# All gathers of the routed rows ahead of the scatters, maxima split as soon as they are there, first rows of a batch loaded in two halves

**Profile.** One profiled execution on the slowest core, in us unless ns is written; L12 is line 12 of the kernel. 1 busy time (PEld: TensorE's weight loads), 2 busy tenths in 40 slices (PEclk: granted clock), 3 DMA queues, 4 the chain that ended last, 5 costly groups with the idle time before them and its releaser, 6 DMA issues.

```text
span 798.4 us, 16034 instructions
## 1 busy us (share of the span) xinstructions
PE 635.7 (80%) x5663; PEld 432.7 (54%) x5663; DVE 511.3 (64%) x1206; ACT 381.7 (48%) x808; POOL 164.7 (21%) x272
## 2 busy tenths in 40 slices
PE   4887599899976669375799999976999999858673
PEld 2565145455555669263567767653455555547572
DVE  7486767777747435785767767456677778564344
ACT  2556056666742434165255555643366667614331
POOL 5205500000003553113000000008200000025432
PEclk9999599999995989698999999987799999959897
DMA  3175834222010110207723330008734320021104
GB/s 84 3 237 142 198 85 87 61 61 62 2 54 24 36 36 28 63 1 188 202 62 74 85 85 4 3 0 204 186 80 91 73 62 2 2 66 41 34 24 126
DMA packets 54437, 59.09 MB, mean 74 GB/s; under 512 B 10200, under 2 KB 46968, under 8 KB 50904
## 3 DMA queue, kind: packets, MB, share of 16 engines
q1 hardware_dynamic: 51000, 52.56, 26.8%
q0 software_dynamic: 2496, 5.12, 2.1%
q10 hardware_dynamic: 864, 0.39, 0.2%
HBM read 38.92 MB, written 18.74 MB: 72 GB/s over the span
## 4 chain that ended last, share of the span: by engine, by line
PE 51%; DMA 17%; DVE 15%; issue 7%; ACT 6%; SPq 1%; POOL 1%; ACTq 1%; DVEq 0%; POOLq 0%; PEldq 0%; another core or an unknown queue 0%
DMA QS<-MT 11%; PE bank L457 8%; PE bank L501 7%; PE bank L473 7%; PE bank L942 6%; PE bank L953 5%; DVE MN L637 3%; DMA PR<-hat_rows,GIDS 2%; DMA KS<-k_parts 2%; DVE HAT L269 1%; PE bank L485 1%; PE bank L308 1%; PE bank L530 1%; PE bank L477 1%; DVE ST L232 1%
## 5 line engine op out<-in xcount | busy, mean ns | idle before, releaser
L637 DVE TENSOR_REDUCE MN<-bank 128x2 f32<-128x512 f32 x384 | 258.0, 690 | 117.5 <-PE bank L457 71.1
L581 ACT ACTIVATE PR<-bank 128x512 f32<-128x512 f32 (+1 forms) x384 | 211.7, 564 | 160.1 <-PE bank L473 95.7
L457 PE MATMUL bank<-KS,QS 126*128 126x256 bf16 (+1 forms) x768 | 157.1, 279 | 13.6 <-DMA KS<-k_parts 7.1
L473 PE MATMUL bank<-QS,KS 128*128 128x256 bf16 (+1 forms) x768 | 146.9, 265 | 22.0 <-DMA QS<-MT 20.7
L501 PE MATMUL bank<-PR,VP 128*32 128x256 f32 (+1 forms) x1536 | 115.2, 373 | 0.7 <-ACT PR L581 0.7
L457 PEld LDWEIGHTS bank<-KS,QS 126*128 126x128 bf16 x768 | 66.0, 104 | 78.3 <-DVE MN L637 39.4
L473 PEld LDWEIGHTS bank<-QS,KS 128*128 128x128 bf16 x768 | 71.9, 98 | 44.9 <-DMA QS<-MT 25.8
L721 POOL COPY VP<-V 128x64 f32<-128x64 f32 x96 | 22.1, 236 | 353.0 <-PE bank L501 353.0
L1102 DVE TENSOR_TENSOR PR<-bank,B1C 128x512 f32<-128x512 f32 x46 | 31.8, 691 | 57.9 <-PE bank L942 43.0
L953 PE MATMUL bank<-W,PR 128*128 x368 | 55.9, 300 | 11.7 <-ACT PR L976 11.7
L942 PE MATMUL bank<-PR 128*128 128x128 f32 x368 | 57.6, 308 | 2.9 <-ACT PR L972 1.6
(11 more groups left out here) (239 smaller groups left out, 888.3 us busy)
## 6 DMA issues: line engine op xcount, KB each, us to landing
QS<-q_parts SPq DMA_DIRECT2D x72, 192.0 KB
KS<-k_parts SPq DMA_DIRECT2D x72, 192.0 KB
q_parts<-QP SPq DMA_DIRECT2D x24, 192.0 KB, 5.5
k_parts<-KP SPq DMA_DIRECT2D x9, 384.0 KB, 5.7
q_parts<-QP SPq DMA_DIRECT2D x24, 128.0 KB, 5.0
W<-in_w SPq DMA_DIRECT2D x1, 2048.0 KB, 13.4
hat_rows<-HAT SPq DMA_DIRECT2D x8, 256.0 KB, 3.0
XT<-moe_out SPq DMA_DIRECT2D x8, 256.0 KB, 3.6
```

The source lines that it names most:

```text
L457: last = pe.matmul(d, QS[0:SHIFT, bass.ds(slot_of(b) + n * S + qt * P, P)], KS[0:SHIFT, bass.ds(slot_of(b) + n * S, w)], start=True, stop= ...
L473: last = pe.matmul(d, KS[:, bass.ds(slot_of(b) + n * S + kt * P, P)], QS[:, bass.ds(slot_of(b) + n * S + lo, S - lo)], start=True, stop=no ...
L581: act.activation(PR[:, (n % 8) * CH:(n % 8) * CH + w], bank[2 + n % 2][:, 0:w], ACT.Exp, scale=HEAD_SCALE).then_inc(s["exped"], 1)
L637: dve.tensor_reduce(out=o, in_=bank[n % 2][:, :].rearrange("p (t k) -> p t k", k=S), axis=AX_X, op=ALU.max, negate=True).then_inc(s["maxed ...
```

**Timings so far.**

| what | value |
|---|---|
| time, median of 3 | 804.1 us (797.97 to 805.84) |
| profiled execution | 800.12 us, span 798.4 us |
| busy: TensorE, VectorE, ScalarE, GpSimd | 80%, 64%, 48%, 21% of the span |
| mean granted TensorE clock | 0.908 of full speed |
| chain that ended last, by engine | TensorE 51%, DMA 17%, VectorE 15%, issue 7%, ScalarE 6% |
| of it the small DMA that writes the maxima (QS<-MT) | 11% |
| of it the gathers (PR<-hat_rows) and the loads of keys (KS<-k_parts) | 2% each |

**Reference program.**

```python
def _L0_ffn_ref(x, ...):                         # x is (8, 256, 128)
    hn = _layernorm(x, ln1_g, ln1_b)
    q, k, v = heads(hn @ wq + bq), heads(hn @ wk + bk), heads(hn @ wv + bv)
    attn = softmax(einsum('bhqd,bhkd->bhqk', q, k) / sqrt(D))
    x = x + (merge(einsum('bhqk,bhkd->bhqd', attn, v)) @ wo + bo)
    hn2 = _layernorm(x, ln2_g, ln2_b).reshape(-1, h)
    idx = argmax(hn2 @ gate_w + gate_b, axis=-1)  # one expert of 8 per token
    mid = relu(einsum('th,ehf->etf', hn2, w1) + b1[:, None, :])
    y = einsum('etf,efh->eth', mid, w2) + b2[:, None, :]
    return x + y[idx, arange(hn2.shape[0])].reshape(b, s, h)

x = x + _L0_attn_a_ref(_layernorm(x), ...)
x = x + _L0_ffn_ref(_layernorm(x), ...)
x = x + _L0_attn_b_ref(_layernorm(x), ...)        # causal, 16 heads of 8
x = x + _L0_ffn_ref(_layernorm(x), ...)
```

**Modification.** In the expert stage GpSimd issues all 16 gathers, each into a buffer of its own in V, before the first scatter; results have eight buffers instead of four, and six products of 512 columns replace eight of 256 ahead of the first tile. In the attention core the high and low parts are made right after the eighth maximum of each half, their transposes and the copy with its DMA come one or two heads earlier, and the second half's copy comes after head 1 of the next batch instead of head 3. The rows of batch 0 are loaded in two halves of eight heads, and these loads are issued before the stores of batch 1. The remaining hunks pass the counter of the expert stage instead of the semaphores.

```diff
@@ -21,8 +21,7 @@
 FC = F // P
 NR = NT + E - 1
 SHIFT = P - 2
-NX = 8
-NY = 4
+NY = 8
 E1 = E + 1
 WARM = 16
 DENSE = 12
@@ -163,9 +162,9 @@
         KW, KK = PR[:, 5 * CH:6 * CH], PR[:, 6 * CH:7 * CH]
         TWS = PR[:, 0:7 * P]
 
-        XS, XST, YS, W1S, MIDT = ([PR[:, o + i * w:o + (i + 1) * w] for i in range(n)]
-                                  for o, w, n in ((0, P, NX), (NX * P, P, 2), ((NX + 2) * P, P, NY),
-                                                  ((NX + 8) * P, F, 2), ((NX + 16) * P, F, 2)))
+        XST, YS, W1S, MIDT = ([PR[:, o + i * w:o + (i + 1) * w] for i in range(n)]
+                              for o, w, n in ((0, P, 2), (2 * P, P, NY), ((NY + 2) * P, F, 2), ((NY + 10) * P, F, 2)))
+        XS = [V[:, i * P:(i + 1) * P] for i in range(NT)]
         XALL = HAT
 
         SLOT1 = QP[:, 0:NT * P]
@@ -184,7 +183,7 @@
         norm_names = "var std hat xt_ps xt "
         parts_names = " qa ka r2 q_done parts0 parts0b parts1 parts2 parts3"
         pa = sems("a", norm_names + "q_ps k_ps v_ps q_ev k_ev v_ev b1_ps scored maxed exped pt_ps pt o_ps done")
-        core_names = ("qk_in0 qk_in1 qk_in2 scored maxed m_hi m_lo m_t m_out shift0 shift1 st exped pv v_padded raw0 raw1 selected "
+        core_names = ("qk_half qk_in0 qk_in1 qk_in2 scored maxed m_hi m_lo m_t m_out shift0 shift1 st exped pv v_padded raw0 raw1 selected "
                       "inverted normed turned o_t projected added")
         ffn_names = ("v_var v_std v_hat v_xt_ps v_xt logits hot below prefix experts taus "
                      "tile1 slot1 sums gids pair1 pair_sums ids x_t x_tb x_k w1 up mid relu down y xu back0 back1 back2 back3 done")
@@ -193,7 +192,8 @@
         s_core = sems("c", core_names)
         s_post = sems("e", ffn_names)
 
-        routed = [sems(f"rows{i}", "stored " + " ".join(f"out{j}" for j in range(NY)) + " " + " ".join(f"in{j}" for j in range(NX))) for i in range(2)]
+        rows = sems("rows", "stored " + " ".join([f"out{j}" for j in range(NY)] + [f"in{j}" for j in range(NT)]))
+        scatters = [len(range(j, NR, NY)) for j in range(NY)]
         prep = sems("prep", "repeated product blocks")
 
         post_ln = dict(var=s_post["v_var"], std=s_post["v_std"], hat=s_post["v_hat"], xt_ps=s_post["v_xt_ps"],
@@ -446,7 +446,9 @@
 
         def core_pe(pe, s, causal, wout):
             def scores(b, n):
-                if n == 0:
+                if n == 0 and b == 0:
+                    pe.wait_ge(s["qk_half"], 96)
+                if n == (8 if b == 0 else 0):
                     pe.wait_ge(s[f"qk_in{b % SLOTS}"], 96 * (b // SLOTS + 1))
                 at_least(pe, s["maxed"], 16 * b + n - 1)
                 dst = bank[n % 2]
@@ -544,9 +546,9 @@
                         values(b - 2, 3, n // 2)
                     if odd and q > 0 and before:
                         values(b - 1, q - 1, n // 2 % 2)
-                    if n == 2 and before:
+                    if n == 1 and before:
                         maxima(b - 1, 1)
-                    if n == 10 and now:
+                    if n == 9 and now:
                         maxima(b, 0)
                     if n in (5, 6, 7, 8) and last_:
                         select(b - 2, n - 5)
@@ -606,13 +608,13 @@
                 for n in range(H):
                     if before:
                         exps(b - 1, n)
-                    if n == 3 and before:
+                    if n == 1 and before:
                         shift(b - 1, 1)
                     if n == 4 and last_:
                         raw(b - 2, 1)
                     if n == 12 and last_:
                         o_turned(b - 2)
-                    if n == 11 and now:
+                    if n == 9 and now:
                         shift(b, 0)
                     if n == 13 and before:
                         raw(b - 1, 0)
@@ -676,10 +678,9 @@
                 for n in range(H):
                     if now:
                         maximum(b, n)
-                    if n == 0 and before:
-                        high(b - 1, 1)
-                    if n == 1 and before:
-                        low(b - 1, 1)
+                        if n % 8 == 7:
+                            high(b, n // 8)
+                            low(b, n // 8)
                     if n == 4 and not now and before:
                         dve.wait_ge(s["added"], EARLY // 2)
                         if acc is U:
@@ -695,10 +696,6 @@
                     if n == 9 and last_:
                         invert(b - 2)
                         divide(b - 2)
-                    if n == 8 and now:
-                        high(b, 0)
-                    if n == 9 and now:
-                        low(b, 0)
                     if n == 15 and last_:
                         add(b - 2)
 
@@ -755,18 +752,26 @@
                 else:
                     sp.wait_ge(parts[b // 2], 80)
                 at_least(sp, s["st"], 16 * (b - SLOTS + 1))
-                sem, o = s[f"qk_in{b % SLOTS}"], slot_of(b)
+                if b == 0:
+                    rows_in(b, 0, SLOT // 2, s["qk_half"])
+                    rows_in(b, SLOT // 2, SLOT, s["qk_in0"])
+                else:
+                    rows_in(b, 0, SLOT, s[f"qk_in{b % SLOTS}"])
+
+            def rows_in(b, lo, hi, sem):
+
+                o = slot_of(b)
                 for i in range(3):
                     rows = slice(3 * DH * i, 3 * DH * (i + 1))
-                    sp.dma_start(QS[rows, o:o + SLOT],
-                                 bass.AP(q_parts, (QPARTS * b + i) * PB, [[SLOT, 3 * DH], [1, SLOT]])).then_inc(sem, 16)
-                    sp.dma_start(KS[rows, o:o + SLOT],
-                                 bass.AP(k_parts, 3 * b * PB, [[SLOT, 3 * DH], [1, SLOT]])).then_inc(sem, 16)
+                    sp.dma_start(QS[rows, o + lo:o + hi],
+                                 bass.AP(q_parts, (QPARTS * b + i) * PB + lo, [[SLOT, 3 * DH], [1, hi - lo]])).then_inc(sem, 16)
+                    sp.dma_start(KS[rows, o + lo:o + hi],
+                                 bass.AP(k_parts, 3 * b * PB + lo, [[SLOT, 3 * DH], [1, hi - lo]])).then_inc(sem, 16)
 
             sp.wait_ge(s_pre["q_done"], 2)
             store_batch(0, parts[0])
+            load(0)
             store_batch(1, s_pre["parts0b"])
-            load(0)
             load(1)
             store_parts(1)
             load(2)
@@ -882,7 +887,7 @@
         def expert_reg(eng, i):
             return eng.value_load(EXI[0:1, i:i + 1], min_val=0, max_val=E - 1)
 
-        def ffn_post_pe(pe, s, rows, first_layer):
+        def ffn_post_pe(pe, s, turn, first_layer):
 
             def logits(t):
                 pe.wait_ge(s["v_xt"], t // 4 + 1)
@@ -926,13 +931,13 @@
             pe.wait_ge(s["experts"], 1)
             if first_layer:
                 pe.wait_ge(ld["moe"], 48)
-            warm(pe, WARM // 2)
+            dense(pe, DENSE // 2, 7)
             for k in range(NR + 2):
                 i = k
                 if i < NT:
-                    pe.wait_ge(rows[f"in{i % NX}"], 16 * (i // NX + 1))
+                    pe.wait_ge(rows[f"in{i}"], 16 * (turn + 1))
                     at_least(pe, s["x_tb"], i - 1)
-                    pe.transpose(bank[i % 2][:, 0:P], XS[i % NX], IDF[:, :]).then_inc(s["x_t"], 1)
+                    pe.transpose(bank[i % 2][:, 0:P], XS[i], IDF[:, :]).then_inc(s["x_t"], 1)
                 i = k - 1
                 if 0 <= i < NR:
                     pe.wait_ge(s["x_k"], i + 1)
@@ -975,7 +980,7 @@
                     act.wait_ge(s["mid"], i + 1)
                     act.activation(MIDT[i % 2], MIDT[i % 2], ACT.Relu).then_inc(s["relu"], 1)
 
-        def ffn_post_dve(dve, s, rows, first_layer, last_layer):
+        def ffn_post_dve(dve, s, turn, first_layer, last_layer):
             ln_variance(dve, post_ln, U, EARLY, EARLY, NT)
             ln_scale(dve, post_ln, EARLY, NT, 2)
             ln_hat(dve, post_ln, U, False, EARLY, NT)
@@ -1111,7 +1116,8 @@
                 i = k - 2
                 if 0 <= i < NR:
                     dve.wait_ge(s["down"], i + 1)
-                    at_least(dve, rows[f"out{i % NY}"], 16 * (i // NY))
+                    if i >= NY:
+                        dve.wait_ge(rows[f"out{i % NY}"], 16 * (turn * scatters[i % NY] + i // NY))
                     dve.tensor_tensor(YS[i % NY], bank[6 + i % 2][:, 0:P], B2R[:, bass.ds(expert[i] * P, P)], ALU.add)\
                         .then_inc(s["y"], 1)
             for c in range(NC):
@@ -1127,34 +1133,26 @@
                     for t in range(4 * c, 4 * c + 4):
                         stats(dve, X, t)
 
-        def ffn_post_pool(pool, s, rows, hr):
-            def fetch(i):
-                at_least(pool, s["x_t"], i - NX + 1)
-                pool.indirect_dma_start(XS[i % NX], None, bass.AP(hr, 0, [[P, T], [1, P]]),
-                                        bass.IndirectOffsetOnAxis(GIDS[:, i:i + 1], 0)).then_inc(rows[f"in{i % NX}"], 16)
-
```

(26 more changed lines are left out.)

**Effect.** The edit saved 3.5% of the run time.

The changed kernel takes 770.3 us (median of 10 runs, 768.2 to 772.8) against 799.9 us before (10 runs); the ratio is 0.9651, 95% interval 0.9616 to 0.9686, so it is 3.5% faster. Some executions of a kernel fall into a slower state, and the ratios compare the fast ones alone, so that a ratio is not quite the quotient of two medians. The profiled executions have spans of 798.4 and 765.2 us, 33.2 us apart. The next table cuts both spans at the same instructions; starts and ends are read from the two timelines.

A forecast was written before the change was run, and what follows sets the result against it. TensorE was taken to carry the chain (51%), held up by DMAs issued late. Terms of 15 + 5 + 22 gave 42 us at best, 36 kept, so 768 us, range 752 to 786.

The forecast's parts named there:

- term of 22 us: Expert stage: an earlier, shorter stop for gathers queued behind scatters saves 11 us per stage, 22 us in all.
- other stops stay: Expert stage: the other stops, in which VectorE and ScalarE wait too, were to remain; no size given.
- Eight buffers suffice: Expert stage: ninth result at about 273.4 needs the first scatter landed, about 271.5, so eight result buffers just suffice.
- Attention cores: Second product's wait for the DMA carrying the maxima, 20.7 us over three cores: copy two heads earlier takes 15 us back.
- term of 5 us: First batch: half the load bytes, issued first, come about 2.5 us earlier in two ffn layers, 5 us.
- The rival: Expert stage: sixteen outstanding gathers paced by landing, about 2.8 us each; stages end some 8 us later; about 818 us; slower 0.04.

**Why the prediction was right, and which of its steps were not.**

The prediction was 768 us (752 to 786) and the kernel takes 770.3 us against 799.9. It summed 15 us for the attention cores, 5 us for earlier first loads and 22 us for the expert stages, and kept 36 of the 42. Measured are 29.6 us, by two parts of about equal size: with the expert part alone the kernel takes 0.9865 of the time before (0.9823 to 0.9908), with the earlier maxima alone 0.9824 (0.9744 to 0.9904), with everything 0.9651 (0.9616 to 0.9686). The main cause of the gain is thus that gathers no longer queue behind scatters (TensorE's waits for them went from 18.1 to 1.6 us) and that the maxima are split earlier (its waits for the split went from 8.2 us to nothing); the earlier first loads gave next to nothing in the end.

**Expert stage: right mechanism, term of 22 us mis-sized.** The step was that the gathers queued behind scatters cost 11 us per stage and that "other stops stay". The late stops did go: once the gathers are done, products follow each other at 0.89 us to the end. But the stages became only 7.7 and 7.8 us shorter, 15.5 instead of 22, because the other stops did not stay as they were. In the kernel before, VectorE stood three times for 2.6 to 3.4 us with no instruction to be seen that released it, while gathers and scatters ran in groups of five or so; with 16 gathers in a row there is one hole of 12 to 13 us per stage instead, in which TensorE got out 16 products in 13 us. Plain loads of the same bytes from another queue removed it (124 products in the same stretch, expert stages of 58.9 and 57.8 us instead of 72.7 and 73.0); eight gathers more made each stage 11.9 us longer; a pause after the tenth gather ended it. So an unbroken run of indirect DMAs on GpSimd, one per 1.25 us, holds TensorE up from about the eighth gather on until 2.4 to 2.7 us after the end of the sixteenth (measured at VectorE's restart; up to 3.8 with 24 gathers, 1.6 to 1.7 after the pause); the backlog of scatters that followed the paused gathers did so again. VectorE and ScalarE wait for TensorE: its report of products that by the model ended at 243.64 came at 258.96, and with 24 gathers VectorE ran at its usual speed in the middle of the run as soon as one such report had come. What in that run does it, the making of the descriptors or the way that the rows are fetched, no run here tells apart, and by what path TensorE is held stays open.

**Eight buffers suffice: right, by another course.** The sum had the first result wait some 9 us for the gathers to end. In fact the hole delayed the result itself to 24.5 us after the indices, when the gathers had all been issued, and no result had to wait for a scatter.

**Attention cores: right size by luck, wrong reason.** The step was that the small DMA of the maxima, issued two heads earlier, would land two heads earlier, and that 15 of the 20.7 us of waiting for it would go; it put the wait at about 1 us in each of some 21 batches, where the trace has 19 waits, 15 of them in the five batches of each core beside which a load runs. The wait stayed: 21.1 us after the change, 18.9 with the earlier maxima alone. The DMA does not move a packet until the load of the next batch, 1.2 MB issued when a batch begins, is at its end; issued earlier it takes 6.1 to 7.1 us instead of 4.4 to 5.4. With that load issued five heads later the wait fell to 4.0 us and the kernel to 747.4 us, 2.9% below the changed one. The Trainium skill, "DMA: Bandwidth & Descriptors", section "Queues, rings and completion order", says that a DMA engine takes turns between its queues packet by packet; by that, unless an engine's whole share of the load counts as one packet, the small DMA would pass the load. The trace shows no such turn: 139 packets of the load and none of the small DMA between 111.0 and 115.8 us, with the small one issued at 110.8.

What the earlier maxima gave came from elsewhere. With them alone the three cores together became some 18 us shorter, and TensorE's waits for the split, 8.2 us before, are all gone: sixteen of 0.2 to 0.3 us and one of 4.2 us. This one lies in batch 0 of layer 1, which fell from 19.7 to 11.8 us. There TensorE had waited 4.2 us for a split on VectorE and 3.6 us for the first small DMA. The split took 4.24 us, to 90.54, because GpSimd had begun an add of 4.49 us at 86.02 and held it up to 90.51; earlier, it took 0.23 us and was over when the add began. The Trainium skill, "SBUF — State Buffer", section "SBUF: two separate sides", says that VectorE and GpSimd share a pair of ports, and that, of an instruction of VectorE with two inputs in SBUF and one of GpSimd that reads SBUF, the one that starts first has them for its whole length; the trace agrees to 0.03 us. It is chance on which side of such an add a split falls: in the changed kernel the first instruction of the second split of that batch is caught for 2.48 us, in layers 1 and 3, but TensorE does not wait for it in either. Some 2 to 3.5 us per core came from the later batches, 1.8 us of it in layers 1 and 3 from the short waits for the split; the rest was not traced to one wait.

**First loads: right, but given back; the term of 5 us came to nothing.** The step was that half the bytes, issued first, come 2.5 us earlier in each of two layers. The first scores do start 2.2 and 1.7 us earlier. The load of batch 1 is issued later for it, and TensorE waits 2.3 and 1.5 us for it at the start of batch 1, which the prediction had left out. The first second product of layer 1 comes at 90.6 us, as against 90.9 with the earlier maxima alone, and that of layer 3 45.9 us after the last value product of layer 2, as against 45.8 in the kernel before. That is also why the core of layer 3 became 1.4 us longer: the later load of batch 1 now runs beside the first small DMA too, whose last packet comes 5.8 us after its issue there and came after 1.5 us before.

The rival, that sixteen outstanding gathers would be paced by their landing at 2.8 us each, did not come: they were issued every 1.25 us throughout.

**What to carry to other kernels.**

Before a small DMA is moved ahead, look at what the DMA queues carry at the new place: behind a large load it lands when the load is over, and then it is the load that has to move (2.9% of the time here, where the earlier small DMA had taken nothing off its wait of 21 us). Indirect DMAs in a long unbroken run are paid for by the engines beside GpSimd; count their run length in the trace, and look for single instructions with "issue" and "remote" ahead of them. A gain that comes out at its predicted size still needs its wait looked up: here the wait was untouched, and the gain came in good part from other waits, half of them one collision that happened to be avoided. A head start for a first load is worth what is left of it at the next point where all loads are needed: here nothing.

**What the hardware showed that was not expected.**

- During an unbroken run of indirect DMAs TensorE got out one instruction per 0.7 us or so, its reports to the other engines came up to 15 us late, and VectorE waited 12 to 14 us for one of them, though the DMA engines were busy for only 19% of the stretch.
- A DMA of 8 KB issued on ScalarE's queue waited more than 5 us for a load on SyncE's queue, and moved its 18 packets within 0.4 us as that ended.
- After the hole TensorE's granted clock was 0.50, the 1.2 GHz level, and products of 0.89 us took 1.71 to 2.08 us for one tile before it was back; beside the 12 us of the hole that is little.
